# Latent attention heads: the scaling of the probabilities moves from GpSimd to VectorE

## The diff under test

The multiplication of the probabilities by their reciprocal sums is taken out of GpSimd's slot and put into VectorE's, behind the copies of z and ahead of the reduction of the squares. The semaphore `norm`, for which TensorE's transposes in the next slot wait, is now raised by VectorE. Shapes and buffers stay as they are.

```diff
@@ GpSimd @@
-                if t.opens:
-                    pool.wait_ge(s["inv"], t.units(1))
-                    b = t.col % 2
-                    nc.gpsimd.tensor_tensor(PR[:, b, :, :, :], PR[:, b, :, :, :],
-                                            tot[:, b, :, :].unsqueeze(3).broadcast_to([P, SPANS, 4, LATENT]),
-                                            ALU.mult).then_inc(s["norm"], 1)
@@ VectorE @@
                     ins.then_inc(s["zdve"], 1)
+                if t.opens:
+                    dve.wait_ge(s["inv"], t.units(1))
+                    v.tensor_tensor(PR[:, b, :, :, :], PR[:, b, :, :, :],
+                                    tot[:, b, :, :].unsqueeze(3).broadcast_to([P, SPANS, 4, LATENT]), ALU.mult
+                                    ).then_inc(s["norm"], 1)
                 if t.closes:
                     dve.wait_ge(s["sq"], t.units(-1))
```

## What the kernel has to compute

```python
G, H, DQK, DV, L, D_IN = (8, 16, 128, 128, 100, 128)
q = (xn @ Wq_w + Wq_b).reshape(b, s, G, H, DQK)
...
qk = jnp.einsum('bsghd,blgd->bghsl', q, kc) * (1.0 / DQK ** 0.5)
att = jax.nn.softmax(qk, axis=-1)
z = jnp.einsum('bghsl,blgd->bsghd', att, vc).reshape(b, s, G * H * DV)
zn = _l2norm(z, G * H * DV) * wz_g1
h1 = jax.nn.silu(zn @ wz_w1 + wz_b1)
```

## Where the time went without the edit

| | |
|---|---|
| time before, median of 3 (us) | 2388.5 (2383.25 to 2388.92) |
| the profiled execution's own time (us) | 2380.87 |
| its span in the trace (us) | 2378.8 |
| mean granted TensorE clock | 0.944 |
| PE busy | 2101.5 us, 88% |
| VectorE (DVE) busy | 1441.1 us, 61% |
| ScalarE (ACT) busy | 1035.3 us, 44% |
| GpSimd (POOL) busy | 414.1 us, 17% |

### Its profile

One profiled execution on the slowest core, in us unless ns is written; L12 is line 12 of the kernel. 1 busy time (PEld: TensorE's weight loads), 2 busy tenths in 40 slices (PEclk: granted clock), 3 DMA queues, 4 the chain that ended last, 5 costly groups with the idle time before them and its releaser, 6 DMA issues. The chain is left out here.

```text
span 2378.8 us, 50143 instructions
## 1 busy us (share of the span) xinstructions
PE 2101.5 (88%) x21588; PEld 1402.9 (59%) x21588; DVE 1441.1 (61%) x2247; ACT 1035.3 (44%) x2028; POOL 414.1 (17%) x267
## 2 busy tenths in 40 slices
PE   5737768999689999866689999999999999999996
PEld 1112325788533333544557777777777777777775
DVE  6859675444445555265437666666667667576675
ACT  0024112332235555214445655555555555555553
POOL 0030051112000000011222112121222212122111
PEclk9968878999889999887889999999999999999998
DMA  9800013221130000000300000101001010000000
GB/s 390 373 9 0 22 51 90 73 74 39 73 92 0 0 0 0 16 10 20 136 1 1 21 37 21 37 1 56 1 21 37 21 37 1 21 37 1 1 1 10
DMA packets 24691, 108.80 MB, mean 46 GB/s; under 512 B 2724, under 2 KB 11972, under 8 KB 16832
## 3 DMA queue, kind: packets, MB, share of 16 engines
q1 hardware_dynamic: 24520, 106.26, 12.3%
HBM read 88.89 MB, written 0.56 MB: 38 GB/s over the span
## 5 line engine op out<-in xcount | busy, mean ns | idle before, releaser
L2590 PE MATMUL gh_psH<-gh_w,gh_zT 128*128 128x256 f32 x2048 | 517.5, 386 | 4.5 <-DVE gh_zT L2530 3.0
L2590 PEld LDWEIGHTS gh_psH<-gh_w,gh_zT 128*128 128x128 f32 x2048 | 359.1, 190 | 90.0 <-issue 54.9
L2419 POOL TENSOR_TENSOR gh_p<-gh_p,gh_tot 128x1600 f32<-128x1600 f32 x64 | 183.2, 2863 | 888.6 <-DVE gh_tot L2520 888.6
L2518 DVE TENSOR_REDUCE gh_tot<-gh_p 128x16 f32<-128x1600 f32 x64 | 116.5, 1820 | 298.6 <-ACT gh_p L2486 298.6
L2607 PE MATMUL gh_psR<-g_xT,gh_qkv 128*128 128x128 f32 x2048 | 250.5, 281 | 4.5 <-ACT gh_qT L2466 3.9
L2607 PEld LDWEIGHTS gh_psR<-g_xT,gh_qkv 128*128 128x128 f32 x2048 | 237.9, 192 | 25.8 <-issue 21.6
L2537 DVE TENSOR_REDUCE gh_dred<-gh_sq 128x128 f32<-128x2048 f32 x64 | 243.4, 3803 | 0.0
L2479 ACT ACTIVATE gh_pT<-gh_psR 100x512 f32<-100x512 f32 x256 | 146.0, 596 | 142.7 <-PE gh_psR L2643 142.7
L2474 ACT ACTIVATE gh_sq<-gh_zT 128x2048 f32<-128x2048 f32 x64 | 122.3, 1911 | 149.8 <-DVE gh_dred L2537 149.8
L2466 ACT ACTIVATE gh_qT<-gh_psR 128x512 f32<-128x512 f32 x256 | 152.8, 597 | 61.8 <-PE gh_psR L2607 61.8
L2511 DVE TENSOR_REDUCE gh_top<-gh_psS 128x16 f32<-128x1600 f32 x64 | 116.8, 1825 | 82.3 <-PE gh_psS L2629 82.3
(11 more groups left out here) (481 smaller groups left out, 3334.1 us busy)
## 6 DMA issues: line engine op xcount, KB each, us to landing
gene_ring<-in_genes SPq DMA_DIRECT2D x39, 1120.0 KB, 11.9
gh_w<-in_g_w SPq DMA_DIRECT2D x8, 2048.0 KB, 8.1
delta_y_rolled<-delta_y SPq DMA_DIRECT2D x32, 448.0 KB
gh_qkv<-in_g_qkv SPq DMA_DIRECT2D x8, 1161.0 KB, 5.2
lstm_w<-in_lstm SPq DMA_DIRECT2D x1, 4608.0 KB, 14.6
lstm_maskB<-lstm_mask_rows SPq DMA_DIRECT2D x4, 1024.0 KB, 13.5
delta_w<-in_delta SPq DMA_DIRECT2D x1, 1408.0 KB, 7.7
g_pre<-in_g_pre SPq DMA_DIRECT2D x1, 1405.0 KB, 6.2
```

The costliest lines, as they stand in the source:

```text
L2419: nc.gpsimd.tensor_tensor(PR[:, b, :, :, :], PR[:, b, :, :, :], tot[:, b, :, :].unsqueeze(3).broadcast_to([P, SPANS, 4, LATENT]), ALU.mult ...
L2590: ins = mm(psH[:, 0:FF2], zT[:, h, :, :].rearrange("p r t -> p (r t)"), W1[:, t.out_group, h, :], start=h == 0, stop=h == GHEADS - 1)
```

## Forecast, written ahead of the run

TensorE sets the pace in the heads, through a closed path from score matmuls over the exponential and VectorE to AT. 62 slots x 1.72 us = 107 us on 2388.5 us gave about 2496 us, range 2480 to 2514.

## Timing with the edit

Change in run time: +4.0%.

The changed kernel takes 2483.0 us (median of 4 runs, 2480.94 to 2486.08) against 2388.3 us before (median of 4 runs, 2383.25 to 2388.92): 94.7 us more, a ratio of 1.0402 with a 95% interval of 1.0384 to 1.042. The prediction was 2496 us with a range of 2480 to 2514.

A forecast was written before the change was run, and what follows sets the result against it.

The forecast's parts named there:

- The main cause: Heads: VectorE's idle time lies before the exponential; the multiplication behind it, about 1.82 us, delays AT and TensorE's score matmuls.
- GpSimd's part was off the path: Heads: the removed 2.86 us of GpSimd per slot saves nothing, its result being needed only in the next slot.
- The rival: Dred without GpSimd beside it: 3.83 to 2.33 us, about 2390 us; chances 0.03 faster, 0.04 within 0.3%.
- The clock: TensorE would pause once a slot; if that lowered its clock, time would lie above 2496 us; no size given.
- The growth of a slot: Each slot in the heads grows by the multiplication's 1.82 us less 0.1 us of slack, about 1.72 us.
- The slack of AT: AT arrives just in time for TensorE's score matmuls; its slack was estimated at 0.1 us per slot.
- The first two: The first two slots of the heads have no dred and can hide the multiplication, leaving 62 slots that grow.

## Review

### Why the prediction was right, and where its size was off

**The main cause: right.** The prediction said that VectorE's free 36% in the heads are of no use, since they lie in front of the exponential, and that a multiplication behind it delays AT, for which TensorE's score matmuls wait. That is why the kernel got slower. It went from 2388.3 to 2483.0 us, and in the heads TensorE's wait for AT rose from 22.8 to 116.0 us, by 93.2 us. An extra multiplication of the same 1.81 us in VectorE's gap ahead of the exponential left the time at 2383.4 against 2383.6 us. Half of the multiplication at the changed place cost 47.9 us. With the whole multiplication put behind AT, the kernel took 2427.4 us and the wait for AT was 22.8 us again.

**GpSimd's part was off the path: right.** The prediction held that nobody waited for the 2.86 us of GpSimd per slot that the change removes. In the kernel before, GpSimd's multiplication ended at 1713.50, and TensorE transposed its result only in the next slot, from 1717.56 on:

```profile
1710.64 2.86 POOL L2419 TENSOR_TENSOR gh_p<-gh_p,gh_tot 128x1600 f32<-128x1600 f32 x1 [12.27 <-DVE gh_tot L2520]
...
1717.56 1.08 PE L2643 MATMUL gh_psR<-ident,gh_p 128*100 128x128 f32 x8
```

**The rival, that GpSimd stretched the reduction of the squares so much that the move would give its whole cost back: it did not hold.** It needed 1.5 us; the mean of the reduction (dred) went from 3.803 to 3.735 us. GpSimd explains at most a part of these 0.07 us, as the reduction's mean was 3.773 us with the multiplication behind AT, also with nothing of it on GpSimd; the rest stays open.

**The clock: a small part.** The prediction left open that TensorE's new pauses might lower its clock. The granted clock was 1.00 of full speed (2.4 GHz) from 1700 to 2100 us before and after. But twice in the heads of the changed kernel it fell to half (1.2 GHz) for a few us, where it was 1.00 from 1234 to 2318 us before:

```profile
core 0: us, PE busy (x) PEld busy (x) DVE busy (x) ACT busy (x) POOL busy (x), PEclk, DMA share, GB/s
1555.00:1558.00 3.00, 3.00 (x12) 2.49 (x11) 2.97 (x2) 1.13 (x2) 3.00 (x2) 0.50 0.03 5
2173.00:2175.50 2.50, 2.50 (x10) 2.00 (x9) 2.46 (x2) 1.08 (x2) 2.50 (x2) 0.50 0.00 0
```

The two slots took 20.14 us instead of 18.45 us, some 3.4 us together. Shortly before, TensorE had paused for 1.79 and 1.71 us, longer than the usual 1.39 us, as AT came later still (the last section says why). Pauses of that kind elsewhere, one of 2.13 us among them, left the clock at 1.00, so what decided it stays open. With the whole multiplication put behind AT the granted clock was 0.50 from 1692.5 to 1695.5 us, after a pause of 2.25 us.

**The growth of a slot: too large.** The step that missed is the term 1.82 - 0.1 = 1.72 us per slot. A usual slot went from 16.99 to 18.45 us, 1.46 us more. Three parts make the difference:

- The slack of AT was put at 0.1 us. Before, the score matmuls began 0.23 us after AT's end; with TensorE waiting they begin 0.05 us after it. So the slack was 0.18 us.
- The multiplication was counted with its full 1.82 us, but the reduction behind it begins 1.74 us after its start (1721.60 to 1723.34), as VectorE's instructions overlap by some 0.07 us. The Trainium skill, Perfetto Trace Analysis, "Optimizing Scalar/DVE Operations", says that the acknowledgement of writes, a part of the profiled latency, overlaps with the next instruction; the trace agrees with such an overlap.
- The reduction of the squares became 0.07 us shorter.

Together 1.74 - 0.18 - 0.07 = 1.49 us. The score matmuls stretched over 1107.1 us before (1211.2 to 2318.3) and over 1203.6 us after (1215.7 to 2419.3): 96.5 us more in 63 slots, against 94.7 us between the medians. The first two kept their length (12.7 and 16.3 us), as the prediction said. The other 61 at the usual growth, 1.48 us on average, make 90 us, where the prediction had 62 x 1.72 = 107 us. Some 3.2 us more lie in six slots where VectorE met GpSimd (described at the end), and 3.4 us in the two slots at the lower clock. These 6.6 us stood in no term of the sum and made up for a part of its excess: that the total came nearer than the term is luck.

### What to carry to other kernels

A busy share says how much idle time an engine has, not where. Before work is moved to an engine that looks free, follow the closed path of one round through all engines and see whether the idle time lies on the same side of the wait as the new work: 1.8 us in the gap ahead of the exponential cost nothing, and behind it 4% of the kernel. Its price per round is the distance to the next instruction's start less the slack of what waits for it, and the slack is read by how soon after its producer the consumer starts when it truly waits.

### What the runs showed of the hardware

With the multiplication moved to VectorE, GpSimd was no longer paced by the probabilities and scaled four quarters of the output weights in one burst, and VectorE then met it. The timeline of the changed kernel in such a slot:

```profile
1706.89 3.80 POOL L2402 TENSOR_TENSOR gh_w<-gh_w,gh_qkv 128x1024 f32<-128x1024 f32 x2 [148.47 <-DMA gh_w<-in_g_w]
1707.92 1.02 DVE L2539 TENSOR_TENSOR g_dacc<-g_dacc,gh_dred 128x128 f32<-128x128 f32 x1
...
1708.86 0.41 DVE L2498 TENSOR_TENSOR gh_aT<-gh_psA,g_bqk 128x256 f32<-128x256 f32 x1
```

The addition to `dacc`, two inputs in SBUF, took 1.02 us instead of 0.29; it ended at 1708.94, 0.15 us after the first of GpSimd's instructions (1.90 us long, to 1708.79). TensorE's pause in this slot was 2.13 instead of 1.39 us. Six of the 64 additions met such a burst and took 0.59 to 1.28 us. With the whole multiplication put behind AT it was the multiplication that met the bursts, and four of 64 took 3.37 to 3.52 us instead of 1.81.

It goes the other way round too. With half of the multiplication left on GpSimd, the two halves started together in the first slot, VectorE's 0.05 us ahead: VectorE's took 0.99 us, and GpSimd's 2.33 us instead of 1.52. In the usual slot VectorE's half began 0.21 us before GpSimd's ended and took 1.06 us. Beside GpSimd, copies from PSUM kept their 1.27 to 1.28 us, and the bias onto AT, with one input in PSUM and one in SBUF, took 0.41 us as elsewhere.

The Trainium skill, SBUF — State Buffer, "Who interferes with whom", says that a VectorE instruction with two inputs in SBUF contends with a GpSimd instruction that reads SBUF, under an exclusive lock, and that one with at most one SBUF input, outside the two-port modes, does not contend; these rows agree.
